# Context product of linear attention by single heads, two steps of k together

**Profiler page.** How to read it: one execution, slowest core, us unless ns; L and a number is a source line. 1 busy time by engine, 2 the same in 40 slices (tenths; PEclk the granted TensorE clock), 3 DMA queues, 4 the chain that set the end, 5 groups by cost and what they waited for, 6 DMA issues and landing times.

```text
span 891.7 us, 17593 instructions
## 1 busy us (share of the span) xinstructions
PE 819.5 (92%) x5836; PEld 766.1 (86%) x5837; DVE 579.9 (65%) x1291; ACT 498.9 (56%) x979; POOL 328.7 (37%) x297
## 2 busy tenths in 40 slices
PE   5899998999998979965699999999999999999994
PEld 4678877888887868954599999999999999999994
DVE  6898888778777524888275754757556575665552
ACT  4555564565544322499365757656566665665552
POOL 3431322332321011200165544556535454554442
PEclk9999999999999989975699999999999999999998
DMA  8300000000000122246125252442425243222222
GB/s 291 118 1 1 1 1 1 1 1 1 1 1 1 48 95 84 86 130 203 72 51 134 43 142 36 107 82 57 127 42 139 39 107 82 47 45 44 44 48 25
DMA packets 45487, 57.53 MB, mean 65 GB/s; under 512 B 7810, under 2 KB 39236, under 8 KB 45316
## 3 DMA queue, kind: packets, MB, share of 16 engines
q0 software_dynamic: 14400, 20.24, 13.7%
q1 hardware_dynamic: 31044, 36.76, 12.4%
HBM read 38.24 MB, written 18.75 MB: 64 GB/s over the span
## 4 chain that ended last, share of the span: by engine, by line
PE 79%; DVE 10%; ACT 5%; issue 3%; DMA 1%; POOL 1%; SPq 0%; ACTq 0%; DVEq 0%; POOLq 0%
PE ps L1548 23%; PE ps L1536 23%; PE ps L1372 8%; PE ps L1330 7%; PE ps L1391 6%; PE ps L1449 3%; PE ps L1381 2%; PE ps L1519 2%; ACT at_lo L750 2%; DVE q_sum L905 1%; PE ps L1469 1%; DVE q_max L898 1%; DVE k_blk L1008 1%; PE ps L1459 1%; ACT x_all L736 1%
## 5 line engine op out<-in xcount | busy, mean ns | idle before, releaser
L805 ACT ACTIVATE hid<-ps,b_col 128x256 f32<-128x256 f32 x296 | 122.6, 465 | 120.9 <-PE ps L1536 120.8
L1251 DVE TENSOR_TENSOR hid_lo<-hid,hid_hi 128x512 fp32r<-128x512 f32 x148 | 102.5, 692 | 113.2 <-ACT hid_hi L813 110.9
L1548 PE MATMUL ps<-w_hi,hid_hi 128*128 128x256 f32 x592 | 170.2, 287 | 1.6 <-DVE hid_lo L1251 1.6
L1536 PE MATMUL ps<-xT_hi,w_hi 128*128 128x256 f32 x592 | 168.5, 285 | 2.2 <-DVE xT_lo L1228 2.2
L1536 PE MATMUL ps<-xT_hi,w_lo 128*128 128x256 f32 x592 | 168.4, 284 | 0.0
L1536 PE MATMUL ps<-xT_lo,w_hi 128*128 128x256 f32 x592 | 168.3, 284 | 0.0
L1548 PE MATMUL ps<-w_lo,hid_hi 128*128 128x256 f32 x592 | 166.5, 281 | 0.0
L1548 PE MATMUL ps<-w_hi,hid_lo 128*128 128x256 f32 x592 | 166.5, 281 | 0.0
L582 POOL DMA_INDIRECT out<-y,y_id x74 | 133.4, 1803 | 53.3 <-DVE y L1260 41.9
L521 POOL TENSOR_TENSOR q_n<-q_exp,q_rec 128x1024 f32<-128x1024 f32 x32 | 61.9, 1936 | 194.8 <-DVE q_rec L906 194.8
L1536 PEld LDWEIGHTS ps<-xT_hi,w_hi 128*128 128x128 f32 x592 | 113.8, 192 | 2.6 <-issue 2.6
(11 more groups left out here) (201 smaller groups left out, 1466.0 us busy)
## 6 DMA issues: line engine op xcount, KB each, us to landing
w_raw<-in_L_ffn_W SPq DMA_DIRECT2D x16, 1024.0 KB, 6.9
x_all<-in_L_attn_x SPq DMA_DIRECT2D x8, 512.0 KB, 9.5
out<-x_all SPq DMA_DIRECT2D x8, 512.0 KB, 3.0
xrows<-x_all SPq DMA_DIRECT2D x8, 512.0 KB, 3.0
listed<-xrows,gid POOLq DMA_INDIRECT x76
out<-y,y_id POOLq DMA_INDIRECT x74, 3.9
wqk_raw<-in_L_attn_w_qkv SPq DMA_DIRECT2D x2, 512.0 KB, 7.4
wqk_raw<-in_L_attn_w_qkv SPq DMA_DIRECT2D x1, 1024.0 KB, 11.8
```

The costliest lines, as they stand in the source:

```text
L805: ins = act.activation(hid[:, m, :], ps[:, k, (m % 2) * BT:(m % 2 + 1) * BT], ACT.Gelu_apprx_tanh, bias=b1_col[:, bass.ds(e, 1), m])
L1251: dve.tensor_tensor(hid_lo[:, m, :], hid[:, m, :], hid_hi[:, m, :].bitcast(F32), ALU.subtract).then_inc(s_hid, 1)
L1536: last = pe.matmul(ps[:, k, (m % 2) * BT:(m % 2 + 1) * BT], w, a, start=st, stop=sp_)
L1548: last = pe.matmul(ps[:, Y0 + i, 0:D], a, w, start=m == 0 and st, stop=m == M - 1 and sp_)
```

**Old kernel.**

| what | value |
|---|---|
| time, median of 3 | 891.25 us |
| profiled execution | 893.38 us, its span 891.7 us |
| TensorE matmul busy | 819.5 us (92%) |
| TensorE weight loads busy | 766.1 us (86%) |
| VectorE busy | 579.9 us (65%) |
| ScalarE busy | 498.9 us (56%) |
| GpSimd busy | 328.7 us (37%) |
| context products (L1391), share of the chain | 6% |

**Task.**

```python
qkv = x @ w_qkv                      # x: 4096 x 256, inner = 1024
q, k, v = (to_heads(q), to_heads(k), to_heads(v))
q = jax.nn.softmax(q * SCALE, axis=-1)
k = jax.nn.softmax(k, axis=-2)       # over the tokens
context = jnp.einsum('bhnd,bhne->bhde', q, k)
out = jnp.einsum('bhde,bhnd->bhne', context, v)
...
return out @ w_out + b_out
```

**Change tried.** The product of a step is made head by head: each `matmul` has the 64 columns of one head of k as weights and the 64 columns of the same head of q as moving data. The first head uses the left half of the array's columns and PSUM partitions 0 to 63, the second the right half and partitions 64 to 127. Up to the last superblock, even steps make two products, odd steps none, and odd steps accumulate two; one signal is sent for both. The two products of a pair lie side by side in one PSUM bank. `k_tok` gets four buffers; `ctx_acc` keeps 64 columns for each slice.

```diff
-KR = 3
+KR = 4
...
-        ctx_acc = sb("ctx_acc", [P, J, P], F32, a_stack)
+        ctx_acc = sb("ctx_acc", [P, J, DH], F32, a_stack)
...
         def products(n):
 
-            lo = n - 1 - (3 if n - 1 < LAST else 2)
-            hi = n - (3 if n < LAST else 2)
-            return range(max(lo + 1, 0), hi + 1)
+            if n >= LAST + 2:
+                return (n - 2,)
+            if n == LAST + 1:
+                return (n - 3, n - 2)
+            return (n - 4, n - 3) if n >= 4 and n % 2 == 0 else ()
+
+        def paired(m):
+
+            return m < LAST
...
             def acc(n):
                 s, j = divmod(n, J)
-                dve.wait_ge(s_ctx, n + 1)
+                dve.wait_ge(s_ctx, n - n % 2 + 2 if paired(n) else n + 1)
                 dve.wait_ge(s_al, n + 1)
                 after(dve, s_acc, n - J + 1)
-                dve.scalar_tensor_tensor(ctx_acc[:, j, :], ctx_acc[:, j, :], k_alpha[:, s % 2, j:j + 1], ps[:, CX, 0:P], ALU.mult, ALU.add).then_inc(s_acc, 1)
+                dve.scalar_tensor_tensor(ctx_acc[:, j, :], ctx_acc[:, j, :], k_alpha[:, s % 2, j:j + 1], ps[:, CX, (n % 2) * DH:(n % 2 + 1) * DH], ALU.mult, ALU.add).then_inc(s_acc, 1)
...
-            for h in range(2):
-                r = slice(h * DH, (h + 1) * DH)
-                last = dve.tensor_reduce(k_sum[r, :], ctx_acc[r, :, r], AX, ALU.add)
-            link(last)
+            link(dve.tensor_reduce(k_sum[:, :], ctx_acc[:, :, :], AX, ALU.add))
...
-                last = dve.tensor_tensor(ctx_n[r, :, r], ctx_acc[r, :, r], bc(k_rec[r, :], 2, [DH, J, DH]), ALU.mult)
+                last = dve.tensor_tensor(ctx_n[r, :, r], ctx_acc[r, :, :], bc(k_rec[r, :], 2, [DH, J, DH]), ALU.mult)
...
                 pe.wait_ge(s_kev, n + 1)
-                after(pe, s_acc, n)
+                after(pe, s_acc, n - n % 2 if paired(n) else n)
                 for t in range(ST):
-                    last = pe.matmul(ps[:, CX, 0:P], k_tok[:, n % KR, t, :], q_n[:, s % 2, t, j * P:(j + 1) * P], start=t == 0, stop=t == ST - 1)
-                last.then_inc(s_ctx, 1)
+                    for h in range(2):
+                        r = slice(h * DH, (h + 1) * DH)
+                        last = pe.matmul(ps[r, CX, (n % 2) * DH:(n % 2 + 1) * DH], k_tok[:, n % KR, t, r], q_n[:, s % 2, t, j * P + h * DH:j * P + (h + 1) * DH],
+                                         start=t == 0, stop=t == ST - 1, tile_position=(0, h * DH))
+                if not paired(n):
+                    last.then_inc(s_ctx, 1)
+                elif n % 2:
+                    last.then_inc(s_ctx, 2)
```

**Effect.** The changed kernel takes 866.49 us (median of 4, 865.26 to 867.15), the one before 891.58 us in the same comparison (890.75 to 893.91).

A forecast was written before the change was run, and what follows sets the result against it. TensorE was taken to set the pace for most of the attention stage, with VectorE nearly as full from 60 to 100 us. Sum: 891 - 14 + 3 - 2 = 878, rounded to 879 us; range 868 to 898 us.

The forecast's parts named there:

- The array work: Attention stage context products: a pair of steps falls from 1.62 to about 0.81 us; after layout changes, 14 us saved for 28 pairs.
- The two layout changes of a pair: Context products: changing the array's layout twice per pair drains it, estimated at 0.15 us each time.
- The rival on weight loads: Context products: weight loads stay one after another, 16 half loads cost the old 0.8 us, drains add; about 898 us; slower 0.22.
- I count 2 us of that; the rest will turn into other waits: TensorE's 13.0 us wait ahead of context products, mostly for the accumulation: only 2 us saved, as pairs wait for older accumulations.
- Where VectorE is full, perhaps 3 us of it is lost: Attention stage, 60 to 100 us, VectorE at 35.62 of 40 us: perhaps 3 us of the array saving is lost.

**Why the prediction was wrong: the array right, the waits mis-sized.**

The gain of 25.1 us has two causes of similar size: the new order, in which a product of TensorE waits for an accumulation of VectorE that is one step older, and the shorter array work. With the new order alone, on whole products, the kernel took 878.3 us, 14.0 us less than before. With products by single heads alone, in the old order, it took 881.2 us, 11.1 us less. The forecast had the second cause and nearly missed the first.

**The array work was sized right.** Forecast: 0.5 us saved per pair of steps, 14 us for 28 pairs. Measured from about step 32 on, in the calm stretches where the steps come evenly: 8.22 us for two steps before, 7.71 us after, 0.51 us per pair. Its parts hold too. The two layout changes of a pair were put at 0.30 us; products by single heads without pairs took 8.04 us for two steps, so leaving out one round trip, to half arrays and back, saves 0.33 us. The Trainium skill, "TensorEngine Tiling (Array Packing)", section Key Properties, says that changing the tiling mode drains TensorE. The trace agrees: the product starts 0.53 us after the transposes ahead of it where it was 0.44 us, and a lone product takes 0.61 us while two in a row take 1.08.

**The rival on weight loads did not happen.** It said that loads stay one after another, for 898 us. The 32 half-size instructions of a pair took 1.08 us, 0.034 us each, where the rival had 1.6 us for them. With the same instructions ordered head after head, so that neighbours share a half, they took 1.47 us and the kernel 876.5 us. Side by side is thus real: alternating, two instructions start within 7 ns and the next two 58 ns after the first, the distance that a single one keeps to the next on its own half. On the whole stretch that is worth a factor of 1.36, less than two because the changes of layout are in both times and because 9 of the 31 starts in the other order still fell within 6 ns of the one before. The Trainium skill, "TensorE: Matmul & The Clock Gate", Part 3, gives 2.38 for three column tiles of 32 with 512 moving columns; no run here shows that shape.

**The failed step: "I count 2 us of that; the rest will turn into other waits".** The forecast saw that pairs wait for older accumulations, and then counted 2 of some 13 us, with no reason for the rest coming back. TensorE waited 12.7 us for the accumulation before, and 3.5 us after; waits for the transposed k rose only from 3.1 to 6.2 us. TensorE's idle time in the stage fell from 14.9 us (275.5 less 260.56 busy) to 8.6 us (249.6 less 240.97). The order alone does this: with whole products it left 2.7 us of the wait, while single heads in the old order left 14.6 us. The mechanism is the lead. Before, a product waits for an accumulation that VectorE makes at the head of the same step, so TensorE stands whenever VectorE is late with the step before. With pairs the accumulation is one step older. With the accumulations of the new order put one step later, so that this lead is gone, the kernel with whole products took 898.6 us in place of 878.3, and TensorE waited 19.4 us for them; the pairs and the four buffers of k were kept in that run.

**One stall cost about 4.5 us, and the forecast gave it no term of its own.** At the start of the last superblock two products shared one PSUM area. The second waited 2.73 us, and then TensorE ran at its lower clock for a while: two matmuls that take 0.70 us elsewhere took 1.20, and the granted clock was 0.87 and 0.79 of full speed in two windows of 10 us. With an area for each of these two alone, and nothing else changed, the step took 4.05 us in place of 8.67 and the kernel was 3.8 us faster. The wait could be read in the trace of before: it is the longest of the eleven for the accumulation.

**"Where VectorE is full, perhaps 3 us of it is lost" was wrong in sign.** From 60 to 140 us VectorE was 36 of 40 us busy, and this was read as its limit. It rose to 37.7 and 38.8 us after, and the changed kernel gained 10.1 us from step 5 to 28 (a step is told by the start of VectorE's reduction of its k), 0.88 us per pair in place of 0.51. Of this the order alone gave 7.3 us. In this stretch TensorE had waited 6.1 us for VectorE and VectorE 5.5 us for TensorE; after the change the first wait was gone and the second was 0.6 us. The two engines were waiting for each other in turn, and neither alone set the pace. Making VectorE's accumulations 128 columns wide again cost nothing that the runs resolve (867.3 us), and 0.7 us from step 5 to 28, so its shorter work is not what opened this stretch.

**The sum, redone from the steps of the two traces:** from step 5 to 56 the lead of the changed kernel grows by 18.8 us, of which 25.5 pairs at 0.51 us are 13.0 us and the rest, 5.8 us, is waits that went (4.2 us of it before step 28). The stall at the last superblock is 4.5 us. Together 23.3 us, against 25.1 us measured. The forecast had 14 us for the array work, 2 us for all the waits, which are 10.3 us here with the stall, and took off 3 us for the full VectorE, of which the runs show nothing. What is left, 1.8 us by step 63 (1.3 at the start of the stage, 0.4 in the last steps), is about as large as single traces differ by chance: in a kernel whose code is the same up to there, the lead at step 5 was 1.54 us.

**What to carry to other kernels.**

When two engines are both 90% busy and wait for each other in turn, ask first how many steps old the result is that each waits for: one step more of lead, with a second PSUM area and a fourth buffer, was worth 14.0 us here by itself, 4.4 us of it at one stall, as much as a third off the array time of the product (14.3 us at the price of the calm stretches). Put products on half arrays in groups, alternate the halves from one instruction to the next, and pay for the change of layout once per group. When a wait of 2 to 3 us on TensorE goes into a sum, look at the granted clock behind it: here a stall of 2.73 us made its step 4.6 us longer.

**What the runs showed of the hardware that was not expected.**

- Half-width fp32 matmuls (128 rows, 64 weight columns, 64 moving columns) on alternating halves start in twos, 6 or 7 ns apart, with the next two 51 or 52 ns later (in some pairs 22 and 36 ns, again two in 58); the same instructions start 58 or 59 ns apart where no second one starts with them. In between the two halves thus give a factor of two. The whole array with 128 columns starts one every 111 or 112 ns.
- Going from the whole array to halves and back cost 0.33 us per round trip (two calm steps 8.04 us with two, 7.71 us with one).
- After gaps of 2.73 us before, and of 2.26 us in the kernel with only the two products separated, the next matmuls ran at the lower clock. After a gap of 2.17 us in the changed kernel, and with a granted clock of 1.00 in the window, they did not. Which gap is followed by a fall is not settled by these runs.
